# Transposes in row halves: two 64x128 tiles side by side in a windowed-attention block

### What is the reference?

```python
h = roll(_ln(x, ln1_g, ln1_b), (-4, -4), axis=(1, 2))
q, k, v = split(_window_partition(h, 8) @ qkv_w + qkv_b, 3)   # 512 windows of 64 tokens
attn = einsum('bhnd,bmhd->bhnm', q, k) * hd ** (-0.5) + bias + mask
out = einsum('bhnm,bmhd->bnhd', softmax(attn), v)
x = x + roll(_window_reverse(out @ proj_w + proj_b), (4, 4), axis=(1, 2))
h2 = _ln(x, ln2_g, ln2_b)
return x + gelu(h2 @ fc1_w + fc1_b, approximate=True) @ fc2_w + fc2_b
```

### What does the change do?

Each 128x128 transpose becomes two, of rows 0 to 63 and rows 64 to 127 of the block, with a 64x64 part of the identity; the row halves go to different PSUM banks. The results lie in another column order, so the reads by the exponential, the copy, the weighing and fc2 have new addresses. The signal to the exponential comes once, after all blocks of a step, and TensorE waits once for the exponentials of the step before. In the MLP the two transposed pieces in flight share a pair of banks, half of each; transposes of a piece wait for the copy of the piece before, and those of piece 1 move into the MLP's loop.

```diff
--- before.py
+++ after.py
@@ -198,7 +198,7 @@
         hidden = [[probs[2 * i + half] for half in range(2)] for i in range(2)]
 
 
-        xT2_bank = [scores[1][:, 0:BANK], scores[1][:, BANK:2 * BANK]]
+        xT2_bank = scores[1].rearrange("q (r y x) -> q y r x", r=2, y=2)
         fc1_bank = [trans, outs2]
 
         x_loaded, params_in = [sem(f"x_loaded{i}") for i in range(2)], sem("params_in")
@@ -642,9 +642,10 @@
 
             def exp(n):
                 for half in range(2):
-                    cols = slice(half * BANK, (half + 1) * BANK)
-                    act.wait_ge(trans_ready, 2 * n + half + 1)
-                    nc.scalar.activation(probsT[n % 2][:, cols], trans[:, cols], ACT.Exp)\
+                    u = slice(half * 4 * N, (half + 1) * 4 * N)
+                    act.wait_ge(trans_ready, n + 1)
+                    nc.scalar.activation(probsT[n % 2][:, :].rearrange("q (r x) -> q r x", r=2)[:, :, u],
+                                         trans.rearrange("q (r x) -> q r x", r=2)[:, :, u], ACT.Exp)\
                       .then_inc(probsT_ready, 1)
 
             def copy_oT(n):
@@ -675,7 +676,8 @@
 
             def copy_xT2(s):
                 act.wait_ge(xT2_ready, s + 1)
-                nc.scalar.activation(xT2[s % 2][:, :], xT2_bank[s % 2], ACT.Copy)\
+                nc.scalar.activation(xT2[s % 2][:, :].rearrange("q (r x) -> q r x", r=2),
+                                     xT2_bank[:, s % 2], ACT.Copy)\
                   .then_inc(xT2_copied, 1)
 
             def gelu(s):
@@ -697,6 +699,13 @@
         def _(pe):
             def mm(out, lhsT, rhs, start=True, stop=True):
                 return nc.tensor.matmul(out, lhsT, rhs, start=start, stop=stop)
+
+            def turned(outs_of_rows, block):
+
+                for r in range(2):
+                    rows = slice(N * r, N * (r + 1))
+                    done = nc.tensor.transpose(outs_of_rows[r], block[rows, :], ident[rows, rows])
+                return done
 
             def copied(kind, of, i):
                 pe.wait_ge(work_taken[kind], COUNT[kind, of, i])
@@ -794,13 +803,12 @@
 
                 pe.wait_ge(shifted, n + 1)
                 pe.wait_ge(scores_taken, 2 * image + 1)
-                for half in range(2):
-                    if n:
-                        pe.wait_ge(probsT_ready, 2 * n - 1 + half)
-                    for t in range(4 * half, 4 * (half + 1)):
-                        done = nc.tensor.transpose(trans[:, t * P:(t + 1) * P],
-                                                   probs[n % 4][:, t * P:(t + 1) * P], ident[:, :])
-                    done.then_inc(trans_ready, 1)
+                if n:
+                    pe.wait_ge(probsT_ready, 2 * n)
+                for t in range(8):
+                    done = turned([trans[:, r * BANK + t * N:r * BANK + (t + 1) * N] for r in range(2)],
+                                  probs[n % 4][:, t * P:(t + 1) * P])
+                done.then_inc(trans_ready, 1)
 
             def weigh(n):
                 image, k = divmod(n, 2)
@@ -814,7 +822,7 @@
                     pe.wait_ge(probsT_ready, 2 * n + u + 1)
                     for h in range(HEADS):
                         for w in range(2):
-                            at = (u * HEADS + h) * P + (w ^ k) * N
+                            at = (w ^ k) * BANK + (u * HEADS + h) * N
                             row = (w * 4 + 2 * k + u) * HEADS + h
                             out = outs[w * N:(w + 1) * N, u * HEADS * VW:(u + 1) * HEADS * VW]\
                                 .rearrange("q (p h d) -> q p h d", p=2, h=HEADS)[:, :, h]
@@ -832,14 +840,14 @@
 
             def transpose_piece(s):
                 pe.wait_ge(xn_ready, S + s + 1)
-                if s >= 2:
-                    pe.wait_ge(xT2_copied, s - 1)
+                if s:
+                    pe.wait_ge(xT2_copied, s)
                 else:
                     pe.wait_ge(scores_taken, PAIRS)
                 for k in range(4):
                     at = s % PIECES * PIECE + k * P
-                    done = nc.tensor.transpose(xT2_bank[s % 2][:, k * P:(k + 1) * P],
-                                               xn[:, at:at + P], ident[:, :])
+                    done = turned([xT2_bank[:, s % 2, r, k * N:(k + 1) * N] for r in range(2)],
+                                  xn[:, at:at + P])
                 done.then_inc(xT2_ready, 1)
 
             for kind, of, i in tasks_at(-1):
@@ -865,7 +873,7 @@
                         fill(kind, of, i)
                 for kind, of, i in tasks_at(n + 0.5):
                     fill(kind, of, i)
-                if n in (PAIRS, PAIRS + 1):
+                if n == PAIRS:
                     transpose_piece(n - PAIRS)
 
             pe.wait_ge(w1_ready, 1)
@@ -894,14 +902,14 @@
                         to = (2 * k + w) * C
                         for half in range(2):
                             for part in range(2):
-                                at = w * BANK + k * P + part * C
+                                at = w * BANK + part * 4 * C + k * C
                                 done = mm(work[s % 2][C * part:C * (part + 1), to:to + C],
                                           hidden[s % 2][half][:, at:at + C], w2[:, half, :],
                                           start=half == 0, stop=half == 1)
                 done.then_inc(y2_ready, 1)
 
             for s in range(S + 1):
-                if 2 <= s + 1 < S:
+                if s + 1 < S:
                     transpose_piece(s + 1)
                 if s < S:
                     fc1(s)
```

### What did one profiled run look like?

How to read it: one execution, slowest core, us unless ns; L and a number is a source line. 1 busy time by engine, 2 the same in 40 slices (tenths; PEclk the granted TensorE clock), 3 DMA queues, 4 the chain that set the end, 5 groups by cost and what they waited for, 6 DMA issues and landing times.

```text
span 489.2 us, 21538 instructions
## 1 busy us (share of the span) xinstructions
PE 437.2 (89%) x9630; PEld 331.7 (68%) x9630; DVE 383.4 (78%) x549; ACT 306.1 (63%) x501; POOL 378.1 (77%) x376
## 2 busy tenths in 40 slices
PE   0665968999999999989999999897999999999995
PEld 0532857787787868868778777784667666666763
DVE  2767596999999999999999999953576677677642
ACT  1223746776776767767767676544767766776761
POOL 2557977999989989989989799722588888888830
PEclk9996988999999999999999999996999999999998
DMA  8400532411511511511111111100030330330333
GB/s 164 75 1 23 132 84 50 115 42 26 127 29 27 131 25 35 121 25 46 25 27 45 24 36 35 25 3 1 3 78 13 89 83 7 88 86 4 88 93 81
DMA packets 9986, 27.10 MB, mean 55 GB/s; under 512 B 3368, under 2 KB 3368, under 8 KB 7976
## 3 DMA queue, kind: packets, MB, share of 16 engines
q1 hardware_dynamic: 9896, 25.74, 22.7%
HBM read 9.21 MB, written 8.39 MB: 36 GB/s over the span
## 4 chain that ended last, share of the span: by engine, by line
PE 64%; DVE 22%; DMA 5%; issue 3%; ACT 2%; SPq 2%; ACTq 0%; DVEq 0%
PE work L699 23%; PE outs L699 14%; PE scores L699 13%; PE scores L801 7%; DVE probs L483 5%; DVE negmax L489 5%; PE scores L841 4%; DVE stat_sum L412 3%; DMA params<-in_params 2%; DVE x L524 2%; DVE x L540 2%; DVE x L534 2%; PE outs L829 2%; PE work L714 1%; DMA kX<-kT 1%
## 5 line engine op out<-in xcount | busy, mean ns | idle before, releaser
L373 POOL TENSOR_TENSOR probs<-probs,negmax 128x1024 f32<-128x1024 f32 x64 | 123.0, 1924 | 21.6 <-DVE negmax L489 21.6
L339 POOL TENSOR_TENSOR stat_rstd<-stat_var,minus_half 128x8 f32<-128x8 f32 (+1 forms) x62 | 105.8, 1707 | 5.0
L647 ACT ACTIVATE probsT<-scores 128x512 f32<-128x512 f32 x128 | 69.7, 595 | 29.1 <-PE scores L801 28.7
L483 DVE TENSOR_TENSOR probs<-scores,bias 128x1024 f32<-128x1024 f32 x64 | 77.9, 1217 | 11.7 <-PE scores L699 11.6
L699 PEld LDWEIGHTS outs<-vX,probsT 128*64 128x64 f32 x2048 | 65.8, 139 | 26.5 <-issue 23.4
L344 POOL TENSOR_TENSOR xn<-x,stat_mean 128x256 f32<-128x256 f32 (+1 forms) x91 | 77.2, 866 | 4.1
L489 DVE TENSOR_REDUCE negmax<-probs 128x16 f32<-128x1024 f32 x64 | 78.1, 1220 | 2.2
L699 PEld LDWEIGHTS work<-params,probs 128*64 128x64 f32 x2048 | 62.2, 138 | 23.5 <-DVE x L577 20.5
L801 PE MATMUL scores<-ident,probs 128*128 128x128 f32 x512 | 71.5, 284 | 4.6 <-issue 4.6
L699 PE MATMUL outs<-vX,probsT 128*64 128x34 f32 x2048 | 72.9, 226 | 0.1
L699 PE MATMUL work<-params,probs 128*64 128x64 f32 x2048 | 66.5, 223 | 0.0
(11 more groups left out here) (61 smaller groups left out, 668.4 us busy)
## 6 DMA issues: line engine op xcount, KB each, us to landing
kX<-kT SPq DMA_DIRECT2D x124, 64.0 KB, 2.0
x<-in_x SPq DMA_DIRECT2D x32, 224.0 KB
out<-x SPq DMA_DIRECT2D x28, 224.0 KB
x<-in_x SPq DMA_DIRECT2D x32, 32.0 KB
out<-x SPq DMA_DIRECT2D x28, 32.0 KB
out<-x SPq DMA_DIRECT2D x16, 56.0 KB
params<-in_params SPq DMA_DIRECT2D x1, 805.5 KB, 12.1
out<-x SPq DMA_DIRECT2D x16, 8.0 KB
```

Source lines behind the costliest of these rows:

```text
L339: nc.gpsimd.tensor_tensor(stat_rstd[:, cols], stat_var[:, cols], minus_half[:, cols], ALU.pow).then_inc(ln_rstd, pieces)
L373: nc.gpsimd.tensor_tensor(e, e, top, ALU.add).then_inc(shifted, 1)
L483: nc.vector.tensor_tensor(e[:, :].rearrange("q (u a m) -> q a u m", u=2, a=2), scores[k].rearrange("q (a u m) -> q a u m", a=2, u=2), b.re ...
L647: nc.scalar.activation(probsT[n % 2][:, cols], trans[:, cols], ACT.Exp)\
```

### How long did it take before?

| | before |
|---|---|
| median of 3 runs | 489.69 us |
| profiled execution | 491.11 us, span 489.2 us |
| TensorE matmul busy | 437.2 us (89%) |
| TensorE weight load busy | 331.7 us (68%) |
| VectorE busy | 383.4 us (78%) |
| ScalarE busy | 306.1 us (63%) |
| GpSimd busy | 378.1 us (77%) |
| share of the chain that ended last | PE 64%, DVE 22%, DMA 5% |

### What happened to the run time?

Change in run time: -3.4%.

The changed kernel takes 476.65 us (median of 4 runs, 471.13 to 480.7) against 489.56 us before: 12.9 us less. The ratio is 0.9662, 95% interval 0.9586 to 0.9739; it leaves out two of the four runs, in which TensorE ran at a lower granted clock (0.966 and 0.943, against 0.972 and 0.974) and which took 478.5 and 480.7 us, so it stands for a larger gain, some 16.5 us, than the medians do. Measured again it takes 475.33 us against 488.37, 13.0 us less, ratio 0.972 (0.9684 to 0.9756). The profiled execution took 474.8 us, with a span of 472.9 us.

A forecast was written before the change was run, and what follows sets the result against it. TensorE was taken to bound the MLP and to share the limit with VectorE in attention. Savings of 6.4 us in the MLP and 7 us in attention sum to 13.4 us, giving 476 us, range 469 to 486.

The forecast's parts named there:

- two terms: MLP 32 x 0.2 = 6.4 us less and attention 7 us less, together 13.4 us.
- Two half-height tiles run side by side: In both stages, a pair of 64-row transposes would take 55 to 60 ns instead of about 110.
- The rival: 64-row weight loads go one after the other, a pair costs 107 ns, kernel about 493 us; slower by over 0.5%: 0.06.
- The MLP's term: In the MLP, each of 32 pieces takes 0.2 us less and all of it counts: 6.4 us.
- the sum: Savings of 6.4 us in the MLP and 7 us in attention, 13.4 us in all, giving 476 us.
- Attention is held by other engines: In attention TensorE gives up 26 us, but VectorE has some 13 us idle, partly kept by step order; 7 us counted.
- The shared pair of banks costs no wait: In the MLP, one piece's copy is over some 3 us before the next transposes start, so sharing costs nothing.
- The first exponential starts little later: In attention, all eight pairs should be done about when four transposes are today, so the exponentials lose little.

### Why was the prediction right?

The forecast was 476 us from 489.7, by two terms: 6.4 us in the MLP and 7 us in attention. The measured time is 476.65 us (475.33 in a second measurement). The gain comes from half-height transposes that run side by side, as was said, and the MLP gives most of it (9.2 us with its part of the change alone, attention's part 2.6). But the two terms were sized wrongly, in opposite directions.

- **Two half-height tiles run side by side: right, and this is the main cause of the gain.** Expected were 55 to 60 ns a pair against about 110 for a full transpose; a pair starts 61 to 63 ns after the one before, a full one after 109. With the same tiles ordered so that all eight upper halves of a step come before the lower ones, a step's transposes take 0.94 us instead of 0.64, and the kernel 485.4 us (there the exponentials also start 0.3 us later). The rival, that weight loads of 128 columns run one after the other and a pair costs 107 ns, did not happen; its 493 us had not been worked out from any row.
- **The MLP's term: right in kind, too small.** It was 32 x 0.2 = 6.4 us. A piece shrank from 4.52 to 4.18 us, which would be 32 x 0.34 = 10.9 us. With the pieces' part of the change alone the kernel took 480.3 us, 9.2 less than before, and the traces, from attention's last bias addition to the end, give 8.3 us (167.4 to 159.0 us). What a piece saved beyond the 0.2 us is the change of tile shape. Before, 202 ns passed between the start of the last 128x128 transpose and fc1, whose tiles are 64x128, and 109 between transposes; now both have one shape, and the last gap is 60 to 63 ns as between pairs. That is 93 ns that the sum left out; 0.05 us in fc1 makes up nearly all of the rest. Attention of the kernel before shows the same price: its two full-height transposes of the attention output take 0.22 us to the next group where that is full height too (2 x 109 ns), and 0.31 us where its tiles have 64 rows. The Trainium skill, "TensorEngine Tiling (Array Packing)", section "Key Properties", states that changing the tiling mode drains TensorE; the 93 ns agree with that.
- **The same shape change was missed in attention, the other way.** The sum took 0.4 us per step off TensorE, 26 us in all; the trace shows 0.23 us, 15 in all. The transposes of the attention output behind them are still 128x128, so a switch that was not there now stands between them: 156 ns from the start of the last pair to the next group, against 62 between pairs. The second of those two transposes also starts 166 ns after the first, where it was 109.
- **Attention is held by other engines: right in direction, the size was luck.** The prediction let VectorE take back most of TensorE's saving and kept 7 of 26 us. In 40 steps at full clock TensorE gave up 40 x 0.23 = 9.3 us and the steps became 5.2 us shorter (177.1 to 171.9), so more than half was kept of a saving that was smaller; VectorE now stands at 98%. Over all 64 steps this would be 8.3 us, an estimate, near the 7 predicted. And it is not VectorE alone that takes the rest: with its maximum cut to half the elements in both kernels, row halves still save 4.4 us, not more, as GpSimd then stands at 98% and, from 200 to 280 us, no other engine is on the chain of waits.
- **The attention part alone measured 2.6 us** less than before (486.9 against 489.5, interval 0.7 to 4.1), not 7 or 8. Its runs had a lower mean clock of TensorE, 0.9715 against 0.981. By the spread of its ten runs that is 3.5 to 4.6 us, an estimate, and it would explain most of the gap. The lower clock was seen in four kernels with row halves; in four more runs of the changed kernel it was weaker (0.9745 against 0.979), and the fastest of them had the lowest clock. What brings it about was not isolated.
- **The shared pair of banks costs no wait: right in the steady part, wrong at the MLP's start.** TensorE is busy for 80.00 of 80 us in the MLP after the change too. But with the shared banks the change also moved the transposes of piece 1 into the loop, and there the copy of that piece (0.60 us) and the load of gelu's table (1.28 us) now stand ahead of the first gelu, for which TensorE waits 1.19 us. The sum had nothing for this; it happens once. The first exponential starts little later, also as said: 0.75 us from the first transpose to it against 0.69 (254.60 to 255.35, before 255.77 to 256.46 us).

So the total was right in part by luck: some 2 to 3 us too little in the MLP (6.4 against 8.3 in the traces and 9.2 by its part alone) met 4.4 us too much in attention (7 against 2.6 by its part alone). The two parts measured alone add up to 11.8 of the 12.9 us.

### What carries over to other kernels?

Two half-height tiles on different rows, writing to different banks, bring the distance of short transposes from 109 to 62 ns here, and all of it counts where TensorE is never idle. Count each change of tile shape between groups, about 0.09 us here, as its own term, and put groups of one shape side by side. Where three engines are close together (89 to 96% busy here), take a saving only down to the next engine's load. Look at the first pieces of a loop as well as at the steady ones: moving one piece's transposes cost 1.19 us here. When a stage is to be credited, run its part alone: the total hid two wrong terms.

### What did the runs show of the hardware that was not expected?

- TensorE can start half-height tiles side by side though four of the other half come first in the order, but for the most part not if eight do. With neighbours in the order from different halves, or all four upper halves of a piece first, a piece's transposes take 0.30 us; a step's take 0.64 us as neighbours and 0.94 with all eight upper halves first.
- The granted clock fell from full to half (2.4 to 1.2 GHz) for 3 to 17 us at a time, and stretches in which TensorE had idled came before. In the changed kernel it was busy for 7.73 of 11 us, with one wait of 2.0 us in which the profile shows nothing waited for:

```profile
60.00:71.00 11.00, 7.73 (x210) 5.96 (x206) 9.63 (x13) 5.69 (x11) 8.01 (x10) 1.00 0.20 52
71.00:84.50 13.50, 12.77 (x218) 9.67 (x220) 9.81 (x13) 7.12 (x15) 11.35 (x12) 0.50 0.37 87
```

With attention's part alone it was 8.78 of 10 us, then seven microseconds at about half clock:

```profile
159.00:169.00 10.00, 8.78 (x241) 6.82 (x241) 9.70 (x14) 7.36 (x14) 9.92 (x8) 1.00 0.69 136
169.00:176.00 7.00, 6.05 (x79) 5.42 (x87) 4.61 (x6) 2.89 (x6) 6.37 (x8) 0.52 0.16 37
```

It is tempting to read from this that an engine made faster idles more while others hold it, and so loses clock. The runs do not bear that out. The kernel before idled as much ahead of its own fall at that place, and that fall took 6.8 us, half as long as in the changed kernel:

```profile
59.00:69.40 10.40, 6.62 (x144) 5.30 (x141) 8.73 (x10) 4.46 (x8) 7.87 (x9) 1.00 0.14 34
69.40:76.20 6.80, 6.45 (x111) 5.72 (x117) 5.00 (x9) 5.00 (x10) 6.28 (x8) 0.54 0.71 158
```

And the kernel with all upper halves first, whose transposes in attention are no faster than before (0.94 against 0.93 us a step) and whose TensorE is busy for 77.15 us from 200 to 280 us, against 76.74 before, had the lowest median clock of all, 0.9635. So the cause of the lower clock stays open.
